# A two-layer graph attention kernel: smaller adjacency checks placed behind the mask signs, with a new split of units between engines

## The diff under test

Seven edits are made together. The checks go from 64 pieces of 2,048 values per partition to 128 of 1,024; their buffers go from two to five, and their four output areas replace two. In the loop over the runs ScalarE issues all four sign groups of run e+2 first and the run's share of checks after them, over seven runs instead of six. The two tables that say which engine compares a unit and which units are direct now differ by chunk: 89 of 128 units are compared on ScalarE (88 before: 22 in each chunk; now 20, 22, 22, 25), and 56 are direct (48 before: 12 in each chunk; now 17, 10, 10, 19). The quarters of chunk 0 are turned at units 0, 2, 4 instead of 1, 3, 5, with their copies moved accordingly, and VectorE compares unit (0, 0) before `take_middle`. Between the layers, the signs of run 0 are issued one group earlier among the roundings.

```diff
-    ON_ACT = [who == "A" for who in H // 2 * ("AVAVAAVA" "AVAAVAAA")]
-    DIRECT = [how == "D" for how in H * "DD-D----"]
+    ON_ACT = [who == "A" for who in
+              "VAVAAVAA" "AVAVAAVA" "AVAVAAVA" "AVAVAAVA"
+              "AVAVAAVA" "AVAAVAAA" "AVAVAAVA" "AVAAVAAA"
+              "AVAVAAVA" "AVAAVAAA" "AVAVAAVA" "AVAAVAAA"
+              "AVAAVAAA" "AVAAVAAA" "AVAAVAAA" "AAAAVAAA"]
+    DIRECT = [how == "D" for how in
+              "DDDDDDDD" "DD-D----" "DD-D----" "DD-D----"
+              "DD-D----" "DD------" "DD-D----" "DD------"
+              "DD-D----" "DD------" "DD-D----" "DD------"
+              "DD-DD-D-" "DD-DD-D-" "DD-DD-D-" "DD-D-D--"]
...
-    CHECKS = 64
+    CHECKS = 128
...
-        check_in = [of_ring(CHECK).bitcast(I32),
-                    moving_flat[:, (NG - 1) * GT * W1:(NG - 1) * GT * W1 + 2 * CHECK].bitcast(I32)]
-        check_out = [s_rows[:, 1, :].bitcast(FP8)[:, n * CHECK:(n + 1) * CHECK] for n in range(2)]
+        free = (NG - 1) * GT * W1
+        check_in = [of_ring(CHECK).bitcast(I32) for _ in range(2)] + \
+            [moving_flat[:, free + n * 2 * CHECK:free + (n + 1) * 2 * CHECK].bitcast(I32) for n in range(3)]
+        CB = len(check_in)
+        check_out = [s_rows[:, 1, :].bitcast(FP8)[:, n * CHECK:(n + 1) * CHECK] for n in range(4)]
...
         def check_part(act, k):
-            act.wait_ge(check_loaded[k % 2], 16 * (k // 2 + 1))
-            if k >= 2:
-                act.wait_ge(check_done, k - 1)
-            act.activation(check_out[k % 2], check_in[k % 2], ACT.Square, bias=minus_one[:, 0:1], scale=2.0,
+            act.wait_ge(check_loaded[k % CB], 16 * (k // CB + 1))
+            if k >= 4:
+                act.wait_ge(check_done, k - 3)
+            act.activation(check_out[k % 4], check_in[k % CB], ACT.Square, bias=minus_one[:, 0:1], scale=2.0,
                            accum_out=checks[:, k:k + 1], saturate=False).then_inc(check_done, 1)
...
                 for k in range(CHECKS):
-                    if k >= 2:
-                        pool.wait_ge(check_done, k - 1)
+                    if k >= CB:
+                        pool.wait_ge(check_done, k - CB + 1)
...
-                        if c == 0 and u in (1, 3, 5):
+                        if c == 0 and u in (0, 2, 4):
                             turn_quarter(pe, u // 2 + 1)
...
                 round_part(act, 0, 0)
-                take_quarter(act, 0)
+                take_quarter(act, 0, range(2))
                 round_part(act, 0, 1)
+                take_quarter(act, 0, range(2, 4))
+                act_unit(act, 0, 0)
+                act_unit(act, 0, 1)
+                take_quarter(act, 1)
...
-                                if u == 4:
-                                    act.wait_ge(scores_out, 16)
-                                take_quarter(act, u // 2)
+                            if u == 2:
+                                act.wait_ge(scores_out, 16)
+                                take_quarter(act, 2)
+                            if u == 4:
+                                take_quarter(act, 3)
...
                 signs(act, 0, 0)
+                act.wait_ge(moving1_ready, 2)
+                signs(act, 0, 1)
                 round_part1(act, 1, 0)
                 round_part1(act, 1, 1)
-                signs(act, 0, 1)
                 elu_exp(act, NC - 1)
+                signs(act, 0, 2)
                 round_part1(act, 2, 0)
                 round_part1(act, 2, 1)
-                signs(act, 0, 2)
...
                 round_part1(act, 3, 0)
+                signs(act, 0, 3)
                 round_part1(act, 3, 1)
-                signs(act, 0, 3)
...
                     fast_closing.act(act, e)
-                    for g in range(NG):
-                        if e + 2 < NR:
+                    if e + 2 < NR:
+                        for g in range(NG):
                             signs(act, e + 2, g)
-                        while done < min(CHECKS, CHECKS * (e * NG + g + 1) // (NG * (NR - 2))):
-                            check_part(act, done)
-                            done += 1
+                    while done < min(CHECKS, CHECKS * (e + 1) // (NR - 1)):
+                        check_part(act, done)
+                        done += 1
...
                 take_high(dve, 0)
+                wait_s(dve, 0, 0)
+                dve_compare(dve, 0, 0)
                 take_middle(dve, 0)
```

More of the change, by code:

```diff
@@ L87, in two_layer_gat @@
     W0 = 2 * PARTS * K0
-    ON_ACT = [who == "A" for who in H // 2 * ("AVAVAAVA" "AVAAVAAA")]
-    NA, ND = sum(ON_ACT), U - sum(ON_ACT)
-    DIRECT = [how == "D" for how in H * "DD-D----"]
+    ON_ACT = [who == "A" for who in
[8 more added lines that the diff above has]
+              "DD-DD-D-" "DD-DD-D-" "DD-DD-D-" "DD-D-D--"]
     GQ = 8
@@ L260, in two_layer_gat @@
             "signs1_ready", "compared1", "below1_ready", "group_ready", "tile_ready", "pair_taken")
-        check_loaded = sems("check_loaded0", "check_loaded1")
+        check_loaded = sems(*(f"check_loaded{n}" for n in range(CB)))
         minus_ready, check_done, odd_ready, odd_in, flag_ready = sems(
@@ L433, in turn_quarter, with take_quarter @@
                 last.then_inc(turned, 1)
-        def take_quarter(act, k):
-            for m in range(CT // 2):
+        def take_quarter(act, k, some=range(CT // 2)):
+            for m in some:
                 n = k * (CT // 2) + m
@@ L490, in round_part, with act_count, dve_count @@
                 act.activation(all_columns[:, :, h, b, q, :], parts0[b], ACT.Copy).then_inc(cast_given, 1)
[L494 to L498, removed]
+        def act_count(c, u):
+            return sum(ON_ACT[:c * U + u])
+        def dve_count(c, u):
+            return c * U + u - act_count(c, u)
         def below_slot(c, u):
@@ L503, in above_count @@
         def above_count(c, u):
-            return c * (U - sum(DIRECT)) + u - direct_count(u)
+            return c * U + u - sum(DIRECT[:c * U + u])
         def above_slot(c, u):
             return ring[:, SLOTS + above_count(c, u) % ABOVE_SLOTS, :]
-        by_above = [c * U + u for c in range(NC) for u in range(U) if not DIRECT[u]]
+        by_above = [n for n in range(NC * U) if not DIRECT[n]]
         def wait_slot(engine, c, u):
@@ L531, in act_unit @@
                 wait_s(act, c, u)
-            if not ON_ACT[u]:
+            if not ON_ACT[c * U + u]:
                 return
@@ L540, in act_unit @@
             if g == UH - 1:
-                act.wait_ge(signs_ready, c * NA + act_count(u + 1))
+                act.wait_ge(signs_ready, act_count(c, u + 1))
                 act.sem_inc(s_read_act, 1)
@@ L557, in dve_unit @@
                 wait_s(dve, c, u)
-            if g + 1 < UH and not ON_ACT[u + 1]:
+            if g + 1 < UH and not ON_ACT[c * U + u + 1]:
                 dve_compare(dve, c, u + 1)
@@ L561, in dve_unit @@
             m = masks[:, c % 2, :].bitcast(I32)[:, g * (JU * C // 4):(g + 1) * (JU * C // 4)]
-            done = unit_ready if DIRECT[u] else below_ready
+            done = unit_ready if DIRECT[c * U + u] else below_ready
             if c == 0 and h == 0 and g % 2 == 0:
@@ L566, in dve_unit @@
                 dve.wait_ge(turned_out, (c + 1) * Q)
-            if ON_ACT[u]:
-                dve.wait_ge(signs_ready, c * NA + act_count(u + 1))
+            if ON_ACT[c * U + u]:
+                dve.wait_ge(signs_ready, act_count(c, u + 1))
                 dve.scalar_tensor_tensor(out=below, in0=below, scalar=1, in1=m, op0=ALU.logical_shift_right,
@@ L571, in dve_unit @@
             else:
-                dve.wait_ge(compared, c * ND + (u + 1 - act_count(u + 1)))
+                dve.wait_ge(compared, dve_count(c, u + 1))
                 dve.tensor_tensor(below, below, m, ALU.bitwise_and).then_inc(done, 1)
-                if all(ON_ACT[u + 1:(h + 1) * UH]):
+                if all(ON_ACT[c * U + u + 1:c * U + (h + 1) * UH]):
                     dve.sem_inc(s_read_dve, 1)
-            if not DIRECT[u]:
-                dve.wait_ge(below_ready, c * (U - sum(DIRECT)) + (u + 1 - direct_count(u + 1)))
+            if not DIRECT[c * U + u]:
+                dve.wait_ge(below_ready, above_count(c, u + 1))
                 wait_above_slot(dve, c, u)
@@ L594, in pe_unit @@
                     of_below = j_tile(below, k)[:, mine]
-                    if DIRECT[u]:
+                    if DIRECT[c * U + u]:
                         of_all = j_tile(masks[:, c % 2, :], j)[:, mine]
@@ L880, in _ @@
                 for k in range(CHECKS):
-                    if k >= 2:
-                        pool.wait_ge(check_done, k - 1)
-                    pool.dma_start(check_in[k % 2], adj_flat[:, k * CHECK:(k + 1) * CHECK]).then_inc(check_loaded[k % 2], 16)
+                    if k >= CB:
+                        pool.wait_ge(check_done, k - CB + 1)
+                    pool.dma_start(check_in[k % CB], adj_flat[:, k * CHECK:(k + 1) * CHECK]).then_inc(check_loaded[k % CB], 16)
```

(9 more changed lines are left out.)

## What the kernel has to compute

```python
# x: (4096, 128) f32; adj: (4096, 4096) int32 of 0 and 1; W: (128, 128); H, D = 4, 32
def layer0(h, adj, W, a):
    Wh = (h @ W).reshape(N, H, D)
    e = s_src[:, None, :] + s_dst[None, :, :]          # two dot products of Wh with a, per head
    e = where(e >= 0, e, 0.2 * e)
    e = where(adj[:, :, None] > 0, e, NEG_INF)
    return elu(einsum('ijh,jhd->ihd', softmax(e, axis=1), Wh))

def layer1(x, adj, a):
    x_tan = logmap0(x)
    e = leaky_relu(x_tan @ a[:128] + (x_tan @ a[128:]).T, 0.2)
    e = where(adj > 0, e, NEG_INF)
    return proj(expmap0(softmax(e, axis=1) @ x_tan))

x = layernorm(x + layer0(x, adj, W, a0))
x = layernorm(x + layer1(x, adj, a1))
```

## Where the time went without the edit

| | before |
|---|---|
| time, median of 3 | 1039.08 us |
| the profiled execution: time, span | 1035.66 us, 1033.8 us |
| granted TensorE clock, mean over the span | 0.928 |
| PE / DVE / ACT / POOL busy | 863.7 / 784.8 / 732.8 / 61.1 us |
| 300 to 400 us (layer 0): PE / DVE / ACT busy | 92.4 / 92.4 / 84.6 us |
| 600 to 650 us (between the layers): PE / DVE / ACT busy | 27.7 / 44.6 / 22.6 us |
| 750 to 800 us (layer 1): PE / DVE / ACT busy, DMA share | 44.4 / 31.5 / 31.7 us, 0.72 |
| 750 to 800 us: granted clock | 0.94 |

### One profiled run, no edit

One profiled execution on the slowest core, in us unless ns is written; L12 is line 12 of the kernel. 1 busy time (PEld: TensorE's weight loads), 2 busy tenths in 40 slices (PEclk: granted clock), 3 DMA queues, 4 the chain that ended last, 5 costly groups with the idle time before them and its releaser, 6 DMA issues.

```text
span 1033.8 us, 24550 instructions
## 1 busy us (share of the span) xinstructions
PE 863.7 (84%) x10868; PEld 698.4 (68%) x10868; DVE 784.8 (76%) x1427; ACT 732.8 (71%) x801; POOL 61.1 (6%) x113
## 2 busy tenths in 40 slices
PE   8567999889998899989779854978888897979691
PEld 6467999889998899988769432545454454535350
DVE  4779887998879988798979878839383847475725
ACT  3889999878998789877748546574757565667501
POOL 2200000000000000000000000010101010101000
PEclk9789999999999999999899987998989898989896
DMA  9988578226481350402110401375767676676300
GB/s 141 154 80 222 67 88 138 106 43 83 63 203 45 36 70 23 185 22 79 27 22 3 163 0 33 107 292 213 270 255 288 251 270 234 249 295 248 129 11 12
DMA packets 46514, 135.00 MB, mean 131 GB/s; under 512 B 6722, under 2 KB 31684, under 8 KB 37572
## 3 DMA queue, kind: packets, MB, share of 16 engines
q0 software_dynamic: 17024, 83.89, 34.5%
q1 hardware_dynamic: 29380, 49.50, 13.3%
HBM read 162.60 MB, written 21.12 MB: 178 GB/s over the span
## 4 chain that ended last, share of the span: by engine, by line
PE 35%; DVE 30%; ACT 12%; DMA 12%; issue 9%; SPq 0%; DVEq 0%; ACTq 0%
PE bank L602 27%; DMA moving<-in_adj_dram 7%; ACT masks L684 5%; DMA ring<-in_adj_dram 5%; DVE ring L550 5%; PE bank L967 4%; ACT s_rows L737 4%; DVE ring L569 3%; PE bank L453 2%; DVE ring L579 2%; DVE ring L573 2%; ACT ring L537 2%; DVE ring L720 1%; DVE evac L618 1%; ACT moving L490 1%
## 5 line engine op out<-in xcount | busy, mean ns | idle before, releaser
L602 PE MATMUL bank<-moving,ring 128*128 128x99 bf16 (+1 forms) x6656 | 459.1, 221 | 32.1 <-DVE ring L579 27.8
L602 PEld LDWEIGHTS bank<-moving,ring 128*128 128x128 fp8e4 x6656 | 397.5, 100 | 36.4 <-DVE ring L579 29.9
L537 ACT ACTIVATE ring<-s_rows,scores 128x1024 fp8e4<-128x1024 f32 x352 | 374.0, 1142 | 22.9 <-PE bank L602 18.4
L602 PE MATMUL bank<-moving,masks 128*128 128x99 bf16 x1536 | 206.1, 209 | 27.9 <-DVE evac L618 14.3
L967 PE MATMUL bank<-moving,masks 128*128 128x387 bf16 x1344 | 228.2, 328 | 0.0
L967 PEld LDWEIGHTS bank<-moving,masks 128*128 128x128 fp8e4 x1344 | 131.6, 98 | 92.4 <-issue 0.2
L602 PEld LDWEIGHTS bank<-moving,masks 128*128 128x128 fp8e4 x1536 | 150.5, 98 | 29.6 <-issue 16.0
L967 PE MATMUL bank<-adj_tiles,masks 128*128 128x387 bf16 x448 | 92.3, 366 | 56.2 <-DVE ring L720 56.2
L579 DVE TENSOR_TENSOR ring<-masks,ring 128x1024 int32<-128x1024 int32 x80 | 98.0, 1225 | 50.8 <-PE bank L602 48.7
L967 PEld LDWEIGHTS bank<-adj_tiles,masks 128*128 128x128 fp8e4 x448 | 47.6, 108 | 97.3 <-DVE ring L720 58.9
L704 DVE SCALAR_TENSOR_TENSOR masks<-masks 128x512 int32<-128x512 int32 (+1 forms) x32 | 24.2, 755 | 117.0 <-ACT masks L684 116.9
(11 more groups left out here) (183 smaller groups left out, 678.2 us busy)
## 6 DMA issues: line engine op xcount, KB each, us to landing
ring<-in_adj_dram POOLq DMA_DIRECT2D x32, 1024.0 KB, 5.2
moving<-in_adj_dram POOLq DMA_DIRECT2D x32, 1024.0 KB, 5.3
masks_kept<-masks SPq DMA_DIRECT2D x4, 4096.0 KB, 17.3
masks<-masks_kept SPq DMA_DIRECT2D x8, 2048.0 KB, 13.1
adj_tiles<-in_adj_dram POOLq DMA_DIRECT2D x24, 512.0 KB, 8.0
s_rows<-score_rows SPq DMA_DIRECT2D x14, 512.0 KB, 5.6
adj_tiles<-in_adj_dram POOLq DMA_DIRECT2D x16, 256.0 KB, 12.3
feat<-in_x_dram SPq DMA_DIRECT2D x4, 512.0 KB, 5.7
```

The costliest lines, as they stand in the source:

```text
L537: last = act.activation(j_tile(below, k), s_rows[:, h % 2, :], ACT.Sign, bias=scores[:, g * JU + k, h:h + 1], saturate=False)
L602: last = pe.matmul(bank[b][:, at + lo:at + hi], mask, moving[:, j, h, lo:hi], start=first, stop=(j == T - 1), skip_group_check=True)
```

## A guess before measuring

TensorE should be layer 1's limit but waits at run heads. Sum: 47 - 5 + 9 + 8 = 59 us off 1039, about 980; a higher clock makes it 977 us, between 957 and 1003.

## On the chip

New time over old: 0.9432, so faster.

The kernel after takes 980.23 us, the median of four runs (978.77 to 982.86), against 1040.11 us for the kernel before beside it (1035.74 to 1042.2). The ratio is 0.9432, 95% interval [0.9394, 0.9471]: 5.7% faster. The prediction said 977 us, between 957 and 1003.

What follows compares the result with a forecast made beforehand.

Steps and rivals of the forecast that it cites:

- 42 us in the runs: Layer 1's runs: about 47 us off for TensorE's waits at run heads, less 5 us given back for the burst.
- Where the runs lose time: Layer 1 run heads: TensorE waits 42.6 us for take_run, as VectorE's splits wait 106.0 us for signs behind checks behind loads.
- With all signs ahead of the checks, the splits end early and VectorE is back: Layer 1 runs: VectorE is back before the first tile is due, so the head wait goes; about 47 us off.
- ScalarE stays under TensorE's length: Layer 1 runs: some 18 half checks, about 21 us a run, fit beside signs and closing; 5 us back for loads.
- 47 us for the waits at the runs' heads: Layer 1: waits at the heads of six longer runs go, each run as long as its matmuls; about 47 us off.
- Between the layers, 9 us less: Between layers: VectorE waits about 4.9 us for each of three sign groups, now a group earlier; about 9 us goes.
- Layer 0, 8 us less: Layer 0: eight more direct units, placed where TensorE waits, and earlier quarters together take 8 us off.
- the 5 forecast: Layer 0, chunks 1 and 2: two direct units fewer in each give back some 5 us.
- the earlier quarters: Layer 0: counted with the direct-unit changes in the 8 us less; no size of their own.
- A few us for a higher granted clock: TensorE no longer pauses, so a higher granted clock may add a few us: from about 980 to 977 us.
- The forecast way to slower: Layer 1: check burst outlasts the run, ScalarE closes late; activations and direct units add some 15 us: 1054 us; slower 0.02.

## Afterwards

### Why the total was right, and which steps were not

The kernel got 5.7% faster mainly because the checks of the adjacency now come in half-size pieces through five buffers instead of two. Their loads get further ahead of ScalarE, so TensorE hardly stands still between the runs of layer 1: the seven long runs take 312.4 us instead of 363.9 us. The new order of ScalarE's stream (all signs of a run first, its checks behind them) shortens the runs as well, but pays for it behind the last matmul. Order and buffers can be told apart, as each was also run without the other (us, seven runs + the stretch behind the last matmul):

| | old order | new order |
|---|---|---|
| 64 large pieces, two buffers | 363.9 + 22.9 | 343.5 + 52.0 |
| 128 small pieces, five buffers | 330.2 + 22.9 | 312.4 + 37.4 |

The buffers with their small pieces give 33.7 us under the old order and 45.7 under the new. The order costs 8.7 us with the two large buffers and gives 3.3 with the five. With all of the change but only two of the five buffers the kernel took 1130.1 us instead of 980.2. Five buffers of large pieces were not tried.

That the sum came out is partly luck. It was put together from 42 us in the runs, 9 between the layers and 8 in layer 0, 59 in all; the two profiled executions have 37.0 (runs and end), 6.5 and 12.6, 56.1 in all.

**Where the runs lose time: right.** The prediction said that TensorE waits at each run's head because VectorE reaches `take_run` late, held up by signs behind checks behind loads. The trace before shows six such waits of 51.2 us together; after, three of 8.9 us are left, and VectorE's waits for signs fell from 106.0 to 0.9 us.

**"With all signs ahead of the checks, the splits end early and VectorE is back": this step failed.** It took the order to be enough. The order does end the wait for signs, but it packs the checks of a run into one burst in front of the next closing (the small ScalarE functions with which `take_run` ends), and VectorE then waits for the closing instead: 105.7 us with the order alone, where TensorE still stood 38.2 us and the kernel took 1045.6 us beside 1036.8 us. The burst is only short enough when its loads are made in advance. The prediction did not price the order without the buffers, and so did not see that the buffers carry most of the gain under either order.

**"ScalarE stays under TensorE's length", with 5 us given back: the term was mis-sized, and in two places.** ScalarE's own work does fit: with all checks made but only the first five pieces loaded the kernel took 955.4 us, and TensorE did not wait between the runs. But with the loads the burst is short of data, mostly 1.65 us a check where 1.14 are work, so the closing waits up to 14 us and the late runs lose 8.9 us in waits and about 2 us in a slow restart. The second place was not in the sum at all: a seventh share of checks now stands before the flag, and the flag before the last closing. The end takes 37.4 us instead of 22.9, 14.5 us more; with the old order and the five buffers it takes 22.9. Together with the waits that is some 26 us, for 5.

**47 us for the waits at the runs' heads: too small, which hid the other miss.** The waits were read up to 965 us, and the sixth, of 8.66 us, stands at 965.66 us; the short wait that was counted as the sixth (4.93 us at the first long run) stayed, at 3.90 us. And each wait before costs another 2 us, since the first 16 matmuls behind it take 4.5 to 5.2 us instead of 2.82. All in all the runs could have given 363.9 - 298.2 = 65.7 us; they gave 51.5, and with the end 37.0 net, against 42 forecast.

**Between the layers, 9 us less: right in kind, 6.5 measured.** The 4.9 us that the prediction took for VectorE's wait for one sign group is the time that ScalarE works on the group; VectorE waited 11.0 us for three, 3.7 each. With the signs of run 0 put back in their old places the kernel took 987.1 us, 6.9 more. In the kernel after the 11.0 us are gone, but ScalarE now rounds later and VectorE waits 4.6 us once for that.

**Layer 0, 8 us less: 12.6 measured, by other parts than named.** The last chunk gave 13.3 us. Its seven more direct units (4.13 us on TensorE against 2.92) and three more compares on ScalarE take work off VectorE, and TensorE's waits there fell from 18.4 to 3.4 us; with the last chunk's tables put back the kernel took 995.4 us, 15 more. The size is not sharp: two executions with the same code for layer 0, the kernel before and the one with the order alone changed, spent 136.6 and 140.2 us in this chunk, and the kernel after spent 123.4. Chunks 1 and 2 gave 3.3 us for the 5 forecast. In chunk 0 the earlier quarters were to gain and the direct units to cost nothing, but together they cost: the first head's sums are taken at 98.1 us instead of 94.1. TensorE now waits 6.6 us there for the load of a quarter. Which of chunk 0's edits costs the 4.0 us was not tried on its own.

**A few us for a higher granted clock: right in sign, too small.** It is 0.949 over the span for 0.928. Between the runs the six slow restarts cost 11.9 us before (their first 16 matmuls took 28.8 us, where six full-speed ones take 16.9), and one of 2.2 us is left. In the last chunk of layer 0 the granted clock rose from 0.94 to 1.00. The forecast put 3 us for it, and 47 us for waits without their restarts.

**The forecast way to slower, that the burst outlasts the run and TensorE waits as before:** it exists. With the new order it is what the kernel does with two buffers, of large or of small pieces (TensorE stood 38.2 and 104.9 us), and a little of it is left with five.

### What to carry to other kernels

When filler work shares an engine with work that others wait for, putting it last turns many short delays into one burst ahead of the next request, and this pays only if the burst's inputs are already there: price order and buffer depth as one change, and look at what the burst stands in front of. Smaller pieces without more buffers make it worse (1130.1 us with two small ones, 1045.6 with two large ones and the same order), as the part of a load that does not shrink with its size is then paid twice as often. And look behind the last matmul: a final wait for "all checks done" ahead of the last closing turns the last share of filler straight into time.

### What the runs showed of the hardware

A load of 1,024 KB took 5.2 us to land (median) with two buffers, and one of 512 KB took 3.9 us with two buffers and 6.0 to 6.2 us with five. The Trainium skill, page "DMA: Bandwidth & Descriptors", section "Anatomy of one DMA — SWDGE (gpsimd) path", splits such a load into about 2.0 us that do not depend on the size and bytes over 436 GB/s. An estimate by it would be 4.4 and 3.2 us; the measured 5.2 and 3.9 us lie above and decide, but half the bytes save 1.3 us, close to the 1.2 us that it would give, so the trace agrees on the fixed part being large.

A check of 2,048 values per partition took 1,996 ns and one of 1,024 took 1,144, so halving costs about 0.29 us per pair: 146.3 us busy for all, in place of 127.8. The Trainium skill, page "ScalarE: Activation LUTs", section "What ACT_TABLE_LOAD costs", has an activation with a per-partition bias at about 280 ns plus 0.833 ns per element, an estimate of 1,986 and 1,133 ns; the trace agrees within 1%.

TensorE's clock in the kernel after, behind the three waits between runs (us, length, PE busy, granted clock, DMA share, GB/s):

```profile
802.00:805.00 3.00, 2.92 (x18) 1.00 0.97 321
850.00:853.00 3.00, 2.97 (x10) 0.50 1.05 407
897.40:900.40 3.00, 2.99 (x18) 1.00 1.05 414
```

So it kept its upper level, 2.4 GHz, through idle times of 1.32 and 2.40 us, and after one of 5.16 us the next three microseconds were granted 0.50, which is 1.2 GHz. With five buffers and the old order, waits of 2.7 to 4.0 us already cost another 1.4 to 1.7 us in the 16 matmuls behind them. The length of a wait alone does not decide it, as the kernel with the signs of run 0 put back shows:

```profile
810.62 4.49 PE L978 MATMUL bank<-adj_tiles,masks 128*128 128x387 bf16 x16 [2.02 <-DVE ring L731]
904.66 2.84 PE L978 MATMUL bank<-adj_tiles,masks 128*128 128x387 bf16 x16 [1.21 <-DVE ring L731]
```

A wait of 2.02 us was followed by a slow restart here (4.49 us for 2.82), and one of 2.40 us in the kernel after was not. So a wait can cost nothing beyond itself or about as much again, and waits of 1.2 to 1.6 us between runs stayed free in every trace here.
